# Moving the work at the ends of both layers of a two-layer attention and mixture-of-experts kernel

### Which function is being tuned?

```python
x = x + L0_xattn(layernorm(x), ctx, ctx, wq, wk, wv, wo, mask0)
x = x + L0_ffn(layernorm(x))     # softmax, top 2 of 8, weights over their sum, experts silu(gate) * up @ down
x = x + L1_xattn(layernorm(x), ctx, ctx, Wq, bq, Wk, bk, Wv, bv, Wo, bo, mask1)
h = layernorm(x)
w, idx = top_k(softmax(h @ gate_w), 8)
pos = cumsum(onehot(idx)) - 1    # place of the token among those of its expert
buf[expert, min(pos, 128)] = h   # then each expert over its 128 slots
x = x + sum_k(out[expert, slot] * w, where pos < 128) + shared(h) * sigmoid(h @ shared_gate)
```

### What was edited?

In phase 8 SyncE issues the load of the last row ahead of weight loads, not behind them. In layer 0 ScalarE stores a row right behind its normalization, and no longer after the phase; the waits for stored rows are recast for that. The positions within the experts (TensorE) and the slots made from them (VectorE) move from head 12 to head 10 in phase 7 and to head 9 in phase 8. GpSimd issues the scatters of one more tile of row 6 ahead of the last rstd; it does layer 0's three clearing operations ahead of the last row's scatters, and in layer 0 no longer waits there for the scatters to land.

```diff
--- before.py
+++ after.py
@@ -313,6 +313,17 @@
 
             return [l * B + j if 0 <= j < B else None for j in (r + 1, r, r + 2, r + 2, r - 1)]
 
+        def routing_head(r):
+
+            return {B - 1: 10, B: 9}.get(r, 12)
+
+        def stores(engine, l, n, done):
+
+            if l:
+                n = engine.value_load(info[0:1, 0, 0:1], min_val=1, max_val=NCH)
+                done = engine.snap(n * B + done)
+            return done * 16 + 16 if isinstance(done, int) else engine.snap(done * 16 + 16)
+
         def wait_apart(engine, sem, value):
 
             engine.wait_ge(sem, value)
@@ -452,7 +463,8 @@
             for d in range(DUMMIES // P):
                 for table in (*row_table, *side):
                     load(table[NTOK + d * P:NTOK + (d + 1) * P, :], blank, s["table_filled"])
-            presets = (at[0]["k_spilled"], at[1]["k_spilled"], *(common[name] for name in ("v_spilled", "q_spilled", "max_rows")))
+            presets = (at[0]["k_spilled"], at[1]["k_spilled"],
+                       *(common[name] for name in ("v_spilled", "q_spilled", "max_rows", "row_stored")))
             sp.wait_ge(s["consts_in"], 16)
             for j, sem in enumerate(presets):
                 sp.dma_start(spare[:, NT + 2 + j:NT + 3 + j], consts[0:1, 0:1]).then_inc(sem, 16)
@@ -532,8 +544,7 @@
                         if row_c is not None:
                             own = in_layer(sp, n, r - 1, i)
                             u_c = in_all(sp, ahead, own)
-                            if row_c:
-                                sp.wait_ge(z["row_stored"], row_c * 16)
+                            wait_apart(sp, z["row_stored"], stores(sp, l, n, own if l == 0 else r - 1))
                             wait_apart(sp, z["xn_ready"], past("xn_ready", u_c))
                             if l:
                                 wait_apart(sp, s["y_added"], own + 1)
@@ -613,8 +624,10 @@
                             expert_weights(sp, l, W0_FORE)
 
                 for r in PHASES:
-                    weights_ahead(r)
+                    if r < B:
+                        weights_ahead(r)
                     scores(r)
+                weights_ahead(B)
                 if not l:
                     wait_apart(sp, z["o_ps"], in_all(sp, ahead, n * B) * 2)
                     for e in range(W0_FORE + 1, E0):
@@ -732,14 +745,24 @@
                             pool.wait_ge(z["oT_ps"], row_b * TT)
                         pool.memset(ot[:, :, :], 0.0).then_inc(z["ot_zeroed"], 1)
                     if r == B:
-                        scatter(row_c - 1, range(1, 2))
+                        scatter(row_c - 1, range(1, TT - 1))
                     scores(r)
                     if r >= 2:
-                        scatter(row_c - 1, range(2 if r == B else 1, TT))
+                        scatter(row_c - 1, range(TT - 1 if r == B else 1, TT))
+                    if r == B and not l:
+                        blanks_for_layer_2()
                     if r >= 1:
                         scatter(row_c, range(TT if r == B else 1))
-                for j in range(2):
-                    pool.wait_ge(z[f"tok_scattered_{j}"], scattered(l, B // 2))
+                if l:
+                    for j in range(2):
+                        pool.wait_ge(z[f"tok_scattered_{j}"], scattered(l, B // 2))
+
+            def blanks_for_layer_2():
+                pool.wait_ge(at[0]["oT_ps"], NTOK // P)
+                pool.memset(zeros, 0.0).then_inc(s["blanks_made"], 1)
+                pool.memset(blanks[:, :, 0:XW], 0.0).then_inc(s["blanks_made"], 1)
+                pool.iota(blanks[:, :, XW].bitcast(I32), pattern=[[0, BLANKS]], base=NTOK, channel_multiplier=1
+                          ).then_inc(s["blanks_made"], 1)
 
             def add0(u):
 
@@ -754,12 +777,9 @@
 
             rows(0)
             pool.wait_ge(at[0]["oT_ps"], NTOK // P)
-            pool.wait_ge(at[0]["row_stored"], B * 16)
+            first_rows = chunks(pool, 0)[0]
+            wait_apart(pool, at[0]["row_stored"], stores(pool, 0, first_rows, pool.snap(first_rows * B)))
             pool.wait_ge(s["pads_made"], 1)
-            pool.memset(zeros, 0.0).then_inc(s["blanks_made"], 1)
-            pool.memset(blanks[:, :, 0:XW], 0.0).then_inc(s["blanks_made"], 1)
-            pool.iota(blanks[:, :, XW].bitcast(I32), pattern=[[0, BLANKS]], base=NTOK, channel_multiplier=1
-                      ).then_inc(s["blanks_made"], 1)
             for e in range(E0):
                 for j in range(2):
                     pool.indirect_dma_start(
@@ -779,7 +799,7 @@
             pool.sem_inc(s["experts0_added"], 1)
             pool.wait_ge(s["blank_filled"], NT * B * 16 + 32)
             rows(1)
-            pool.wait_ge(at[1]["row_stored"], 2 * B * 16)
+            wait_apart(pool, at[1]["row_stored"], stores(pool, 1, None, B))
             experts_add(pool)
 
         @block.tensor
@@ -814,6 +834,7 @@
                 if row_b is not None:
                     q_b = q_stack[row_b % QS]
                 rows = ROW_MAX if l else ROW_NEG
+                route_at = routing_head(r)
 
                 def scores_for_maximum(own, base, mask_keys, h, half_):
                     v = 2 * h + half_
@@ -1038,7 +1059,7 @@
                                 rows_transposed(u_c)
                             elif h == 7:
                                 logits(u_c)
-                            elif h == 12:
+                            if h == route_at:
                                 positions(u_c)
                             if l and 7 <= h < 7 + 2 * SHK:
                                 if h % 2:
@@ -1201,6 +1222,10 @@
                         last = act.activation(xw[row_c % 2][:, t, 0:D], x[:, t, :], ACT.Identity,
                                               bias=nmr[:, t:t + 1], scale=rstd[:, t:t + 1])
                     last.then_inc(z["xn_ready"], 1)
+                    if not l:
+                        wait_apart(act, z["o_added"], u + 1)
+                        act.dma_start(row_table[0][row_c * T:(row_c + 1) * T, :].rearrange("(t p) n -> p t n", p=P),
+                                      x[:, :, :]).then_inc(z["row_stored"], 16)
 
                 def row_kept(u, k):
                     act.wait_ge(z["xnT_ps"], u * 2 + k + 1)
@@ -1279,11 +1304,8 @@
                 row_a, row_b, row_k, _, row_c = rows_of_phase(l, r)
                 tokens = lambda table, b: table[b % B * T:(b % B + 1) * T, :].rearrange("(t p) n -> p t n", p=P)
 
-                if row_c is not None:
-                    if l:
-                        wait_apart(act, s["y_added"], in_layer(act, n, r) + 1)
-                    else:
-                        wait_apart(act, z["o_added"], in_all(act, ahead, in_layer(act, n, r)))
+                if row_c is not None and l:
+                    wait_apart(act, s["y_added"], in_layer(act, n, r) + 1)
                     act.dma_start(tokens(row_table[l], row_c), x[:, :, :]).then_inc(z["row_stored"], 16)
 
             def kept0(u):
@@ -1540,7 +1562,7 @@
                                 (logits0, logits1)[l](u_c, st)
                             elif h == 9:
                                 (router0, router1)[l](row_c, u_c, st)
-                            elif h == 12:
+                            if h == routing_head(r):
                                 dispatch(row_c, u_c, l, st)
                             if l and h >= 9 and h % 2:
                                 shared_act(own_c, (h - 9) // 2)
```

### What does the profiler show before the change?

One profiled execution on the slowest core, in us unless ns is written; L12 is line 12 of the kernel. 1 busy time (PEld: TensorE's weight loads), 2 busy tenths in 40 slices (PEclk: granted clock), 3 DMA queues, 4 the chain that ended last, 5 costly groups with the idle time before them and its releaser, 6 DMA issues. The chain is left out here.

```text
span 1811.4 us, 28832 instructions
## 1 busy us (share of the span) xinstructions
PE 1372.0 (76%) x7186; PEld 840.2 (46%) x7230; DVE 876.7 (48%) x2541; ACT 650.1 (36%) x1214; POOL 725.1 (40%) x643
## 2 busy tenths in 40 slices
PE   2679998899797288888556888989988887638850
PEld 1334455445343276677422445455454443336640
DVE  4556666665653132333235666666756642313320
ACT  1123544354344031112112564654745554113310
POOL 5110122122022553444321123745646456657671
PEclk9689999999999598999766999999999899869985
DMA  4444344634624376566545424646336232039978
GB/s 137 121 137 132 98 133 138 180 101 148 182 87 136 103 189 171 127 127 178 108 113 145 136 77 143 209 142 174 92 98 200 77 116 94 13 87 314 238 110 169
DMA packets 160662, 248.19 MB, mean 137 GB/s; under 512 B 25928, under 2 KB 127529, under 8 KB 156424
## 3 DMA queue, kind: packets, MB, share of 16 engines
q1 hardware_dynamic: 109090, 170.48, 31.7%
q0 software_dynamic: 38176, 47.72, 14.1%
q10 hardware_dynamic: 13254, 28.35, 4.3%
HBM read 148.14 MB, written 137.39 MB: 158 GB/s over the span
## 5 line engine op out<-in xcount | busy, mean ns | idle before, releaser
L1248 ACT ACTIVATE work<-yy 128x512 f32<-128x512 f32 x512 | 278.1, 595 | 460.0 <-PE yy L842 214.3
L1512 DVE TENSOR_REDUCE mxu<-sc 128x2 f32<-128x512 f32 x512 | 329.8, 687 | 211.9 <-PE sc L832 199.5
L721 POOL DMA_INDIRECT slot_rows<-xw_row,slots x320 | 315.3, 985 | 277.0 <-DVEq L1699 154.6
L832 PE MATMUL sc<-k_max,q_stack 96*128 96x256 bf16 (+1 forms) x1024 | 198.5, 293 | 39.7 <-DVE mxu L1512 27.0
L842 PE MATMUL yy<-q_stack,k_exp 102*128 102x512 bf16 x512 | 183.7, 399 | 8.5 <-ACT work L1248 4.1
L749 POOL DMA_INDIRECT row_table<-work,idx x72 | 111.2, 1544 | 138.2 <-DVE work L1757 115.6
L832 PEld LDWEIGHTS sc<-k_max,q_stack 96*128 96x128 bf16 (+1 forms) x1024 | 99.3, 103 | 143.4 <-DVE mxu L1512 53.2
L856 PE MATMUL mm<-work,v_now 128*32 128x512 f32 x1024 | 136.6, 617 | 0.7 <-ACT work L1248 0.4
L685 POOL TENSOR_TENSOR rstd_front<-var_front,half 128x4 f32<-128x4 f32 x16 | 21.4, 1340 | 287.8 <-DVE var_front L1432 287.8
L828 PE MATMUL sc<-fore,ident_b 128*128 x256 | 103.5, 404 | 31.2 <-DVE mxu L1512 27.9
L1097 PE MATMUL sc<-work,fore 128*128 128x256 f32 x432 | 102.0, 391 | 4.0 <-issue 3.3
(11 more groups left out here) (251 smaller groups left out, 2351.1 us busy)
## 6 DMA issues: line engine op xcount, KB each, us to landing
q_stack<-q_scratch SPq DMA_DIRECT2D x96, 256.0 KB
k_max<-k_scratch SPq DMA_DIRECT2D x102, 128.0 KB, 3.1
k_exp<-k_scratch SPq DMA_DIRECT2D x102, 128.0 KB, 2.8
q_scratch<-fore SPq DMA_DIRECT2D x96, 128.0 KB
q_stack<-in_w SPq DMA_DIRECT2D x30, 384.0 KB, 5.3
slot_rows<-work ACTq DMA_DIRECT2D x8, 1284.0 KB
work<-slot_rows SPq DMA_DIRECT2D x64, 160.5 KB, 3.8
work<-slot_rows SPq DMA_DIRECT2D x37, 265.0 KB
```

The source lines that it names most:

```text
L721: pool.indirect_dma_start(out=slot_rows[l], out_offset=bass.IndirectOffsetOnAxis(ap=slots[b % 2][:, t, k:k + 1].bitcast(U32), axis=0), in_ ...
L832: last = pe.matmul(sc_a[v % 2][:, t, :], q_a[0:rows, h, columns], k_max[0:rows, h, :], start=bool(l), stop=bool(l) or t == 1)
L1248: act.activation(probs[:, h % RING, c, :], sc_b[c], ACT.Exp).then_inc(z["exp_done"], 1)
L1512: dve.tensor_reduce(mxu[:, 2 * (v % 2):2 * (v % 2) + 2, v // 2], sc_a[v % 2], AX.X, ALU.max).then_inc(z["a_read"], 1)
```

### How long did it take before?

| | |
|---|---|
| time, median of 3 runs | 1809.91 us (1809.85 to 1815.03) |
| the profiled execution: its time / its span | 1813.24 us / 1811.4 us |
| mean granted clock of TensorE | 0.894 of full speed |
| TensorE busy | 1372.0 us (76%) |
| VectorE busy | 876.7 us (48%) |
| ScalarE busy | 650.1 us (36%) |
| GpSimd busy | 725.1 us (40%) |
| slot scatters (L721) in the chain that ended last | 6% of the span |

### What was predicted before the run?

Gains come only from the two layer ends, where GpSimd sets the pace, and a little from row loads between: 7.4 + 7 + 3 = 17.4 us, so 1792.5 us, between 1784 and 1801, faster by over 0.3% with 0.93.

### Faster or slower?

Change in run time: -0.9%.

The changed kernel took 1791.76 us (median of 6 runs, 1787.03 to 1796.61), the kernel before 1809.62 us in the same comparison (6 runs, 1801.57 to 1815.03): a ratio of 0.991, 95% interval 0.9882 to 0.9939, so 11 to 21 us faster.

A forecast was written before the change was run, and what follows sets the result against it.

The forecast's parts named there:

- 7.4 us at the end of layer 0: End of layer 0: 4.8 us from clearing and wait, 2.6 us from an early row load; the feed-forward inherits it whole.
- 7 us at the end of layer 1: End of layer 1: rstd from 1544.43 to about 1542.7, chosen experts to first scatter from 11.4 to about 6 us.
- 3 us between the ends: Layer 0 between the ends: 5 us from row loads not waiting for a store, less 2 us for TensorE's possible wait.
- Layer 0, clearing moved into an idle stretch: End of layer 0: clearing in GpSimd's idle stretch and no wait for landed scatters save about 4.8 us.
- Layer 0, the last row earlier: End of layer 0: VectorE waits for the last row's load; loading it early saves about 2.6 us.
- Layer 1, a row loaded early but held by scatters: End of layer 1: eight more scatters (10.2 us) ahead of rstd move it only from 1544.43 to about 1542.7.
- some 8 us: End of layer 1: without eight weight loads ahead of its load, the last row is ready some 8 us earlier.
- Layer 1, positions ahead of the shared expert: End of layer 1: positions no longer wait behind the shared expert; chosen experts to first scatter, 11.4 us, becomes about 6.
- The 2 us counted against it: Layer 0's last full phase: TensorE may now wait for the chosen experts, taking 2 us off the 5 us gain.

The follow-up runs named there:

- second trace of the changed kernel: The changed kernel, unaltered, run again beside the kernel before on another occasion: 1795.06 us, ratio to before 0.9935 (0.991 to 0.9959).
- a kernel that differs from the changed one only in layer 0: The changed kernel with layer 0's three clearing operations and wait for landed scatters put back behind the last scatters: 1797.54 us, ratio to before 0.9952.
- the other trace of the old end: The kernel before with only layer 0's row store moved into the phase, with its waits: 1805.71 us, ratio to before 1.0003.
- the first comparison: The changed kernel against the kernel before, 6 runs each: 1791.76 against 1809.62 us, ratio 0.991 (0.9882 to 0.9939).
- the second: The changed kernel, unaltered, again against the kernel before (1808.32 us, 13 runs): 1795.06 us, ratio 0.9935 (0.991 to 0.9959).

### Why was the prediction right, and where a step of it missed?

The forecast was 1792.5 us, a gain of 17.4; measured were 1791.76 us and 17.9. Of its three terms, 7.4 us at the end of layer 0 and 7 us at the end of layer 1 hold in the traces, the second one within wide bounds; 3 us between the ends don't.

**The main cause** is idle time of GpSimd at the two layer ends, which the change takes out, about 7 us at each: it waited for the last row and its expert slots, and in layer 0 did its clearing behind the last scatters. At the end of layer 0 the first feed-forward add came 85.95 us after rstd of row 6, and 93.01 before; at the end of layer 1 the first scatter of row 7 came after 81.44 us, and 88.57 before. That is 7.1 + 7.1 = 14.2 us. In a second trace of the changed kernel the two stretches were 86.0 and 82.4 us. The 7.1 us of layer 1 is the less certain one. With only the row store of layer 0 moved, which leaves the end of layer 1 as before, that stretch was 92.7 us, and in a kernel that differs from the changed one only in layer 0 it was 84.0: by these traces the gain there is 4.5 to 11.3 us.

**Layer 0, clearing moved into an idle stretch, forecast 4.8 us: right.** The distance from the last row's first scatter to the first padding scatter fell from 14.99 to 10.26 us, which is the bare time of eight scatters. With clearing and wait put back into the changed kernel it was 15.85 us, 5.6 more, and the first add came 6.2 us later. The kernel's ratio to before was then 0.9952 (0.9928 to 0.9976), where the changed kernel had 0.991 and 0.9935; the intervals overlap. It is the largest part of this end.

**Layer 0, the last row earlier, forecast 2.6 us: right in size.** rstd of the last row came 2.3 us earlier. It was the store inside the phase that did it, not the load order: with the weight loads put ahead again rstd didn't move by 0.1 us, and with the store moved alone it moved 2.2 us. Alone, 1.4 us of that gain reached the first padding scatter and 0.2 us the first add, and the kernel's time was 1.0003 (0.9983 to 1.0023) of before. Whether it needs the moved clearing to arrive is not shown: the piece from the padding to the add, 21.3 to 22.5 us in the traces, varies by as much as was lost.

**Layer 1, a row loaded early but held by scatters, forecast 1.7 us: the mechanism right, the size not settled.** The row was ready 4.6 us before GpSimd took up rstd (1527.97 and 1532.59), and rstd gained 1.8 us; in the second trace of the changed kernel it gained 0.9. With the weight loads put back ahead of the last row rstd came 63.5 us after that of row 6, against 62.5 and 63.4, although VectorE then idled 11.77 us: GpSimd's queue was nearly as late as the row. With one scattered tile instead of two ahead of rstd, rstd came at 58.3 us and the first scatter of the last row at 81.4, against 81.4 and 82.4. So the early load was real (rstd came 5.9 us earlier than in the kernel before, 9.1 us earlier than in the other trace of the old end, whose clock was the same; the prediction had some 8 us), and the extra tile took most of it back, as forecast.

The gain also depends on how long phase 7 takes. The old rstd waits for the row's load, which went out 51.7 us after rstd of row 6 at a granted clock of 1.00 in phase 7 and 54.5 us after it at 0.88 (with only the store of layer 0 moved): rstd came at 64.2 and 67.4 us. The new one waits for GpSimd's scatters: 62.5 us at 0.88, 63.4 us at 0.96. The comparison in the table sets a fast phase 7 of before beside a slow one of the changed kernel, which the prediction did not consider.

**Layer 1, positions ahead of the shared expert, forecast about 5.4 us: right.** The distance from chosen experts to first scatter fell from 11.4 to 6.1 us. With the positions put back to head 12 it was 11.6 us, and the experts' first add came 5.4 us later. This is the best shown part of this end: the distance was 11.4 to 12.5 us in the three traces with head 12, and 6.1 to 7.6 us in the four with head 9 and two tiles ahead of rstd.

**The step that missed: 3 us between the ends.** The prediction took the row load in each full phase of layer 0 to be held by the store of the row before, and counted 5 us for it. The row store moved alone gave 1.0003 (0.9983 to 1.0023) of the time before, which excludes a gain of 5 us and only just holds one of 3. In the trace of before SyncE never waited for a store in the six full phases: the row load went out right behind the key loads that stand ahead of it in the queue. SyncE waited for a store only in phase 7, 4.3 us, and in phase 8, 7.8 us, ahead of the last row. With the store moved alone the load left up to 1.7 us earlier in a phase, and the six phases together took 368.1 us. They took 372.7 us before, but 368.4 and 372.8 us in the two traces of the changed kernel, so the difference lies within what one program shows. The 2 us counted against it, for TensorE waiting at head 10 in phase 7, are not there either: in layer 1 that phase took 40.5 us with head 10 and 40.9 with head 12, at the same granted clock, and in layer 0 the last row's output product started 29.4 us after rstd of row 6 with head 10 and 29.5 with head 12. The error was to take a wait in the program's text for a wait in time. In the trace of before, VectorE waited for that load only twice in layer 0, 10.8 us in all, and 6.5 of those belong to the last row, which had been counted already; the other wait, 4.2 us, was still 3.2 us with the store moved alone and 3.5 us in the changed kernel.

**That the sum came so near is partly luck.** What the stretches show is 14.2 us. The 17.9 us of the first comparison and the 13.3 us between the medians of the second lie on either side of it. The two profiled executions differ by another 5.5 us in a piece that is the same in both programs, the feed-forward of layer 0 and what follows up to layer 1's first phase with exponentials: 315.3 us before, 308.6 to 312.6 in the seven other traces. That piece was longest in the trace of before, by chance as far as the runs tell.

**What stays open.** The first phase with exponentials of layer 0 (80.1 us before) took 82.2 to 82.8 us in the changed kernel's traces and in all its variants, and 80.0 us in the kernel with the store alone. The operations of that phase are the same in all of them; about 2.5 us that no run here explains. How much of each end's gain reached the last instruction is not shown by time, as the intervals of single parts are about as wide as the parts.

### What carries over to other kernels?

At a stage's end, look for the engine that works without idle gaps on the last item, and move what doesn't depend on the item into the gap ahead of it: here three clearing operations and a wait, moved or dropped, gave back 4.7 us of GpSimd's time at that end. Where two things arrive at one point (a row and a busy engine), removing the later arrival of one gains only up to the other; compare both times before counting, and over more than one trace, since each may follow another engine. A wait that stands in the program costs something only if the trace has an idle time that ends with it, on an engine that others wait for.

### What did the runs show of the hardware?

The same phase of the same code is granted a different TensorE clock from run to run. Busy time by stretch, for phase 7 of layer 1 (rstd of row 6 to the end of the row); columns are the stretch, its length, busy time and count of TensorE, weight loads, VectorE, ScalarE and GpSimd, then granted clock, DMA share and GB/s. The kernel before:

```profile
1480.20:1520.40 40.20, 36.06 (x172) 17.49 (x172) 12.51 (x44) 27.68 (x42) 30.85 (x32) 1.00 0.06 12
```

The changed kernel:

```profile
1470.10:1513.40 43.30, 38.70 (x162) 20.18 (x162) 12.67 (x43) 26.93 (x40) 33.32 (x34) 0.88 0.06 11
```

The changed kernel again:

```profile
1477.80:1518.30 40.50, 36.68 (x166) 18.36 (x162) 12.56 (x44) 27.69 (x42) 31.12 (x32) 0.96 0.06 11
```

A full phase of layer 0 shows the same, first the changed kernel:

```profile
353.00:414.60 61.60, 55.69 (x339) 29.97 (x338) 41.46 (x125) 27.84 (x54) 15.17 (x15) 1.00 0.49 141
```

and the changed kernel again:

```profile
355.10:419.60 64.50, 58.66 (x341) 30.88 (x339) 41.57 (x125) 27.95 (x54) 15.20 (x15) 0.95 0.48 138
```

The same program and phase took 61.6 us at 1.00 and 64.5 us at 0.95 there. In phase 7 of layer 1, eight transposes of the row took 1.10 us before and 1.97 us in the changed kernel, at granted clocks of 1.00 and 0.50, the higher and the lower of the two levels (2.4 and 1.2 GHz); the engine had waited 2.84 us ahead of the slow ones and 1.38 us ahead of the fast ones. The Trainium skill, "TensorE: Matmul & The Clock Gate", Part 1, says that the throttled state is the default and that activity releases it; this pair of groups agrees, in that the slow one stands behind the longer wait. Such differences of 3 us in a phase are as large as single parts of this change. The median, and distances that hold no disputed phase, are what can be compared.

GpSimd's scatters follow each other at 1.28 us (0.97 us each and 0.30 us between) at both layer ends, so 32 of them are about 41 us at the end of layer 1. The Trainium skill, "DMA: Bandwidth & Descriptors", in the section on SWDGE, HWDGE and iDMA, says that for transfers issued from GpSimd one of its own cores computes the descriptors in software; the rows agree in so far as GpSimd itself is busy 0.97 us for each.
